# Loads of the small weights moved into the normalisation ahead, and the output stored by chunks

## The diff under test

Two new holders, `RouterWeights` and `LatentWeights`, own the routers' and the latent part's weights with a semaphore of their own; layer 0's two dense matrices go into the existing `DenseWeights`. All are issued by SyncE in the pair of normalisations ahead, behind the gain and shift; the router's load stands ahead of the expert weights'. `route` and `latent_and_mlp` lose their SyncE part. The last `experts` stores each 512-token chunk of `x` as its final sum is done, and waits for the four stores in its own block; the block with the single store is gone. The holders' semaphores are cleared when the feed-forward part ends, which adds three clears and barriers behind layer 0's, one behind layer 2's and one behind layer 3's.

```diff
+class RouterWeights:
+    def __init__(self, nc, ctx, name, w, b, E):
+        sem = stage_semaphores(nc, ctx, name)
+        self.w = ctx.enter_context(nc.sbuf_tensor(f"{name}_w", [P, E], F32))
+        self.b = ctx.enter_context(nc.sbuf_tensor(f"{name}_b", [P, E], F32))
+        self.w_in = sem("w_in")
+        self.arrays = (w, b)
+        self.loaded = 16 * (1 + (b is not None))
+    def load(self, sp):
+        w, b = self.arrays
+        sp.dma_start(self.w[:, :], w).then_inc(self.w_in, 16)
+        if b is not None:
+            sp.dma_start(self.b[:, :], b.partition_broadcast(P)).then_inc(self.w_in, 16)
+class LatentWeights:
+    def __init__(self, nc, ctx, name, u_t, u, v, gamma, E):
...
+        self.loads = [(self.uv[:, 0, :], u), (self.uv[:, 1, :], v), (self.u_t[:, :], u_t), (self.gamma[:, :], gamma)]
@@ normalise_twice
-            if next_weights is not None:
-                next_weights.load(sp)
+            for holder in next_weights:
+                holder.load(sp)
@@ route
-        @block.sync
-        def _(sp):
-            sp.dma_start(w[:, :], w_dram).then_inc(w_in, 16)
-            if b_dram is not None:
-                sp.dma_start(b[:, :], b_dram.partition_broadcast(P)).then_inc(w_in, 16)
...
-            pe.wait_ge(w_in, 16 * n_loads)
+            pe.wait_ge(w_in, router.loaded)
@@ latent_and_mlp
-        @block.sync
-        def _(sp):
-            sp.dma_start(w[:, :], router).then_inc(route_in, 16)
-            sp.dma_start(b[:, :], router_b.partition_broadcast(P)).then_inc(route_in, 16)
-            sp.dma_start(w1[:, :], w1_dram).then_inc(mlp_in, 16)
-            sp.dma_start(w2[:, :, :], w2_dram).then_inc(mlp_in, 16)
-            for dst, src in ((uv[:, 0, :], u_dram), (uv[:, 1, :], v_dram), (u_t[:, :], u_t_dram),
-                             (gamma[:, :], gamma_dram)):
-                sp.dma_start(dst, src).then_inc(latent_in, 16)
@@ experts, SyncE, behind the loads of the gates
+            if result is not None:
+                for c in range(CH):
+                    at = slice(c * CW, (c + 1) * CW)
+                    sp.wait_ge(x_ready, c + 1)
+                    sp.dma_start(result[:, at], x[:, at]).then_inc(stored, 16)
+                sp.wait_ge(stored, 16 * CH)
@@ block_stack, layer 0 (layers 2 and 3 alike, with (router, weights))
+                router = RouterWeights(nc, held, "router0", a["l0_router"], a["l0_router_b"], 64)
+                dense = DenseWeights(nc, held, "dense0", a["l0_w1"], None, a["l0_w2"], None)
+                latents = LatentWeights(nc, held, "latents0", a["l0_u_t"], a["l0_u"], a["l0_v"], a["l0_gamma"], 64)
+                normalise_twice(nc, psum, "norm0f", x, xn, router_in, mean_w, pick, 1e-5, a["l0_ln_g"], a["l0_ln_b"],
+                                (router, dense, latents))
...
-        stored = ctx.enter_context(nc.semaphore("stored"))
-        with nc.Block() as block:
-            @block.sync
-            def _(sp):
-                sp.dma_start(out, x[:, :]).then_inc(stored, 16)
-                sp.wait_ge(stored, 16)
```

More of the change, by code:

```diff
@@ L124, in __init__, with load @@
         self.w_in = sem("w_in")
-        self.loads = [(self.w1[:, :], w1), (self.w2[:, :, :], w2), (self.b1[:, :], b1), (self.b2[:, :], b2)]
+        self.loads = [(self.w1[:, :], w1), (self.w2[:, :, :], w2)]
+        if b1 is not None:
+            self.loads += [(self.b1[:, :], b1), (self.b2[:, :], b2)]
+    def load(self, sp):
+        for dst, src in self.loads:
+            sp.dma_start(dst, src).then_inc(self.w_in, 16)
+class RouterWeights:
[6 more added lines that the diff above has]
+        self.loaded = 16 * (1 + (b is not None))
+    def load(self, sp):
+        w, b = self.arrays
[4 more added lines that the diff above has]
+    def __init__(self, nc, ctx, name, u_t, u, v, gamma, E):
+        sem = stage_semaphores(nc, ctx, name)
+        self.u_t = ctx.enter_context(nc.sbuf_tensor(f"{name}_u_t", [P, E], F32))
+        self.uv = ctx.enter_context(nc.sbuf_tensor(f"{name}_uv", [E, 2, P], F32))
+        self.gamma = ctx.enter_context(nc.sbuf_tensor(f"{name}_gamma", [P, 1], F32))
+        self.w_in = sem("w_in")
+        self.loads = [(self.uv[:, 0, :], u), (self.uv[:, 1, :], v), (self.u_t[:, :], u_t), (self.gamma[:, :], gamma)]
     def load(self, sp):
@@ L242, in _, with normalise_twice @@
                                             ALU.mult).then_inc(unit_ready, 1)
-def normalise_twice(nc, psum, name, src, first, second, mean_w, pick, eps, gain, shift, next_weights=None):
+def normalise_twice(nc, psum, name, src, first, second, mean_w, pick, eps, gain, shift, next_weights):
     H = CW // 2
@@ L1509, in _, with route @@
                                                ALU.add, ALU.add).then_inc(x_ready, 1)
-def route(nc, psum, name, t, w_dram, b_dram, E, gates_t, ident, kind):
+def route(nc, psum, name, t, router, E, gates_t, ident, kind):
     with ExitStack() as ctx:
@@ L1523, in route @@
         sem = stage_semaphores(nc, ctx, name)
-        w = sb("w", [P, E])
-        b = sb("b", [P, E])
+        w, b, w_in = router.w, router.b, router.w_in
         logits = sb("logits", [P, TT, E])
@@ L1538, in route @@
         expert = sb("expert", [P, E])
-        w_in = sem("w_in")
         expert_ready = sem("expert_ready")
@@ L1548, in route @@
         turned_out = sem("turned_out")
-        n_loads = 1 + (b_dram is not None)
         block = ctx.enter_context(nc.Block())
-        @block.sync
-        def _(sp):
-            sp.dma_start(w[:, :], w_dram).then_inc(w_in, 16)
-            if b_dram is not None:
-                sp.dma_start(b[:, :], b_dram.partition_broadcast(P)).then_inc(w_in, 16)
         @block.gpsimd
@@ L1583, in link @@
                 dve.wait_ge(step, count[0])
-            dve.wait_ge(w_in, 16 * n_loads)
+            dve.wait_ge(w_in, router.loaded)
             for i in range(TT):
                 dve.wait_ge(logit_ready, i + 1)
-                if b_dram is None:
+                if router.arrays[1] is None:
                     ins = nc.vector.tensor_copy(logits[:, i, :], psum[:, i % 4, 0:E])
@@ L1633, in _, with latent_and_mlp @@
             nc.scalar.activation(t2[:, :, :], t1[:, :, :], ACT.Exp).then_inc(act_out, 1)
-def latent_and_mlp(nc, psum, name, xn, t, x, ident, router, router_b, w1_dram, w2_dram, u_t_dram, u_dram, v_dram,
-                   gamma_dram):
+def latent_and_mlp(nc, psum, name, xn, t, x, ident, router, dense, latents):
     E, HB = 64, 4
@@ L1649, in latent_and_mlp @@
         sem = stage_semaphores(nc, ctx, name)
[L1651 to L1654, removed]
+        w, b, route_in = router.w, router.b, router.w_in
+        w1, w2, mlp_in = dense.w1, dense.w2, dense.w_in
+        u_t, uv, gamma, latent_in = latents.u_t, latents.uv, latents.gamma, latents.w_in
         hidden = sb("hidden", [P, HB, CW])
-        u_t = sb("u_t", [P, E])
-        uv = sb("uv", [E, 2, P])
-        gamma = sb("gamma", [P, 1])
         squares = sb("squares", [E, 2, P])
@@ L1681, in latent_and_mlp @@
         mixed = sb("mixed", [E, CH, CW])
-        route_in = sem("route_in")
-        mlp_in = sem("mlp_in")
-        latent_in = sem("latent_in")
         logit_ready = sem("logit_ready")
@@ L1853, in _, with experts @@
             add_latent(CH - 1)
-def experts(nc, psum, name, t, residual, gates_t, gates_dram, weights, x, kind):
+def experts(nc, psum, name, t, residual, gates_t, gates_dram, weights, x, kind, result=None):
     E, HB = 8, 4
@@ L1893, in experts @@
         x_ready = sem("x_ready")
+        stored = sem("stored")
         b_ready = sem("b_ready")
@@ L2147, in block_stack @@
             narrow_layer(0, a["l0_wq"], a["l0_wk"], a["l0_bq"], a["l0_bk"], None, None, heads, True)
[L2148 to L2151, removed]
+            with nc.sbuf_tensor("router_in0", [P, S], F32) as router_in, ExitStack() as held:
+                router = RouterWeights(nc, held, "router0", a["l0_router"], a["l0_router_b"], 64)
[3 more added lines that the diff above has]
+                                (router, dense, latents))
+                latent_and_mlp(nc, psum, "ffn0", xn, router_in, x, ident, router, dense, latents)
             narrow_layer(1, a["l1_wq"], a["l1_wk"], a["l1_bq"], a["l1_bk"],
@@ L2175, in block_stack @@
             weights = ExpertWeights(nc, held, "experts2", a["l2_w1"], a["l2_b1"], a["l2_w2"], a["l2_b2"], 4)
-            normalise_twice(nc, psum, "norm2f", x, xn, t, mean_w, pick, 1e-5, a["l2_gamma"], a["l2_beta"], weights)
-            route(nc, psum, "route2", t, a["l2_gate"], None, 8, gates_t, ident, "probs")
+            router = RouterWeights(nc, held, "router2", a["l2_gate"], None, 8)
+            normalise_twice(nc, psum, "norm2f", x, xn, t, mean_w, pick, 1e-5, a["l2_gamma"], a["l2_beta"],
+                            (router, weights))
+            route(nc, psum, "route2", t, router, 8, gates_t, ident, "probs")
             experts(nc, psum, "moe2", t, xn, gates_t, dram("gates2_dram", (8, S)), weights, x, "gelu")
```

(15 more changed lines are left out.)

## What the kernel has to compute

```python
x = x + attention(layernorm(x))
# layer 0: x_flat = layernorm(x)
r = clip(_layernorm(x_flat, ln_g, ln_b) @ router_W.T + router_b, -10, 10)   # 64 experts
phi, idx = top_k(softplus(r), 8)
Z = phi / (sum(phi) + EPS) * tanh(sum(phi))
dyn = einsum((einsum(x_flat, unit_rows(raw_U)[idx]) * Z), unit_rows(raw_V)[idx]) * gamma
x = x + gelu(x_flat @ W1.T) @ W2.T + dyn
# layer 1: a plain two-matrix MLP
# layers 2 and 3: t = norm(layernorm(x)); gates = top 2 of 8 from t @ gate_w (+ gate_b)
y = sum(gate[e] * (act(t @ w1[e] + b1[e]) @ w2[e] + b2[e]) for e in range(8))
x = x + layernorm(x) + y
```

## Where the time went without the edit

| what | value |
|---|---|
| time, median of 3 runs | 4311.85 us (4306.65 to 4313.66) |
| the profiled execution: own time, span | 4309.18 us, 4307.3 us |
| TensorE, VectorE, ScalarE busy | 88%, 79%, 62% |
| mean granted TensorE clock | 0.942 |
| SyncE's waits at line 36 (barriers between blocks) | 12.8 us in 31 waits, the longest 0.7 us |
| a 256 KB transfer from SBUF to DRAM (`k<-proj_parts`, 12 of them) | 2.1 us from issue to landing, median |
| first load of layer 0's input, four of 256 KB (`x<-in_x_t`) | 3.7 us from issue to landing, median |

### One profiled run, no edit

How to read it: one execution, slowest core, us unless ns; L and a number is a source line. 1 busy time by engine, 2 the same in 40 slices (tenths; PEclk the granted TensorE clock), 3 DMA queues, 4 the chain that set the end, 5 groups by cost and what they waited for, 6 DMA issues and landing times. The chain is left out here.

```text
span 4307.3 us, 74226 instructions
## 1 busy us (share of the span) xinstructions
PE 3808.1 (88%) x30090; PEld 1337.5 (31%) x30090; DVE 3399.3 (79%) x3555; ACT 2663.3 (62%) x4847; POOL 405.2 (9%) x315
## 2 busy tenths in 40 slices
PE   5888888788888887899999999999889788888889
PEld 2222223222222232233333333333244222222243
DVE  6999993699999546698988889898411499999465
ACT  2999995269999821345445444545433279999734
POOL 1000000100000024000000000000012200000035
PEclk6999998889999988899999999999889789999989
DMA  2000000210000010000000000000121200000111
GB/s 66 2 5 5 2 5 10 60 15 5 2 5 5 9 52 7 1 6 6 11 6 6 6 11 6 6 11 6 50 47 32 45 11 5 2 5 5 34 48 42
DMA packets 54767, 71.27 MB, mean 17 GB/s; under 512 B 20608, under 2 KB 32528, under 8 KB 53776
## 3 DMA queue, kind: packets, MB, share of 16 engines
q1 hardware_dynamic: 53856, 65.40, 5.9%
q10 hardware_dynamic: 576, 1.18, 0.1%
HBM read 55.41 MB, written 8.00 MB: 15 GB/s over the span
## 5 line engine op out<-in xcount | busy, mean ns | idle before, releaser
L874 DVE TENSOR_REDUCE att_tile_max<-psum 128x2 f32<-128x1024 f32 x1536 | 1746.3, 1220 | 39.1 <-PE psum L722 38.9
L858 ACT ACTIVATE att_probs<-psum 128x512 f32<-128x512 f32 x3072 | 1630.8, 597 | 113.8 <-PE psum L734 77.9
L753 PE MATMUL psum<-att_probs,v_ext 128*32 128x256 f32 x12288 | 985.2, 393 | 29.1 <-ACT att_o_sb L843 29.1
L1355 ACT ACTIVATE att_probs<-psum,exp_scale 128x512 f32<-128x512 f32 x1024 | 620.6, 689 | 573.1 <-PE psum L1252 573.0
L722 PE MATMUL psum<-k_all,q_all 24*128 24x512 f16 x3072 | 627.2, 406 | 246.2 <-DVE att_tile_max L874 186.7
L1374 DVE TENSOR_REDUCE att_tile_max<-psum 128x2 f32<-128x1024 f32 x512 | 627.2, 1225 | 191.0 <-PE psum L1233 182.5
L734 PE MATMUL psum<-q_all,k_all 26*128 26x512 f16 x3072 | 676.8, 388 | 3.6
L1403 DVE TENSOR_TENSOR att_sums<-att_sums,att_probs 128x1024 f32<-128x1024 f32 x448 | 559.2, 1251 | 21.8 <-ACT att_probs L1355 21.7
L1269 PE MATMUL psum<-att_probs,att_v_all 128*64 128x512 f32 x2048 | 495.4, 605 | 0.0
L722 PEld LDWEIGHTS psum<-k_all,q_all 24*128 24x128 f16 x3072 | 145.7, 91 | 929.1 <-DVE att_tile_max L874 840.5
L753 PEld LDWEIGHTS psum<-att_probs,v_ext 128*32 128x32 f32 x12288 | 244.8, 108 | 381.7 <-issue 314.4
(11 more groups left out here) (319 smaller groups left out, 2865.7 us busy)
## 6 DMA issues: line engine op xcount, KB each, us to landing
moe_gate<-gates_dram SPq DMA_DIRECT2D x64, 256.0 KB, 3.2
att_inverse_all<-inv SPq DMA_DIRECT2D x64, 128.0 KB, 3.0
experts_w<-in_l_w SPq DMA_DIRECT2D x24, 256.0 KB, 5.8
k_all<-k SPq DMA_DIRECT2D x36, 96.0 KB
q_all<-q SPq DMA_DIRECT2D x36, 96.0 KB
k<-proj_parts SPq DMA_DIRECT2D x12, 256.0 KB, 2.1
q<-proj_parts SPq DMA_DIRECT2D x12, 256.0 KB, 2.3
att_inverse_all<-inv SPq DMA_DIRECT2D x36, 64.0 KB
```

What stands on the lines that cost most here:

```text
L753: mm = nc.tensor.matmul(psum[32 * j:32 * j + 32, O_BANK, at], v_ext[:, kt, 4 * g + j, :], probs[:, 4 * (s % SLOTS) + j, at], start=kt == 0 ...
L858: nc.scalar.activation(probs[:, 4 * (s % SLOTS) + j, :], psum[:, bank(("score", s, j)), :], ACT.Exp, scale=float(8 ** -0.5) / HALF_SCALE * ...
L874: nc.vector.tensor_reduce(tile_max[:, (p // TT) % 2, j0:j0 + 2, i // CH, i % CH], psum[:, 2 * (n % 2):2 * (n % 2) + 2, :], AX.X, ALU.max). ...
L1355: nc.scalar.activation(probs[:, 4 * (s % SLOTS) + j, :], psum[:, bank(("score", s, j)), :], ACT.Exp, scale=exp_scale).then_inc(ring_taken, 1)
```

## A guess before measuring

Only loads issued at three stage starts hold TensorE back there, ahead of dependent chains. 8.4 + 1.8 - 1.7 = 8.5 us takes 4311.85 to about 4303.3 us, expected between 4298 and 4309.

## Timing with the edit

The edit hardly moved the run time (-0.21%).

The changed kernel takes 4299.84 us (median of 20 runs, 4295.85 to 4303.17) where the kernel before takes 4309.05 us (20 runs, 4305.45 to 4315.31): 9.2 us less, a ratio of 0.9979 with a 95% interval of 0.9972 to 0.9985. The forecast was 4303.3 us, a fall of 8.5 us.

A forecast was written before the change was run, and what follows sets the result against it.

The forecast's parts named there:

- The waits themselves: TensorE waiting for the router's loads at the stage starts of layers 0, 2 and 3: 3.9, 1.5 and 3.0 us removed.
- the sum: The three waits removed at the stage starts, all passing through to the kernel's time: 8.4 us.
- The forecast's way to a slower time: Added barriers cost 1.3 us each and TensorE runs longer at the lower clock: about 4314 us; slower by over 0.2%: 0.04.
- The added barriers: Four added clears and barriers, three behind layer 0 and one behind layer 2: about 0.4 us each, 1.7 us lost.
- The end: Last sum to span's end, 6.0 us before: 0.1 us wait, 2.5 us transfer, 1.6 us clears; gain 1.8 us.

## Review

### Why the prediction was right, and which terms were off

**The main cause.** Before, TensorE stood idle at the start of three stages until a small load issued in that very stage had landed; the change loads these weights during the normalisation ahead, and the engine is released by the barrier. With only these three waits put back into the changed kernel, by a second load of the routers that nothing reads, the time went from 4299.84 to 4309.66 us, against 4309.95 us for the kernel before in the same runs: a fall of 0.3 us was left of 9.2 us.

**The waits themselves, said to be worth 3.9, 1.5 and 3.0 us in layers 0, 2 and 3: right.** TensorE's idle time at the three starts fell by 4.05, 1.75 and 2.75 us. The work between the barrier at the start and the next stage, or the third dense sum in layer 0, tells what passed through; behind that sum layer 0 differs between executions without a change. The columns are the two kernels of the change and four others: the kernel before with the chunked store alone; layer 0's part of the change alone; the changed kernel with the holders of a stage sharing one clear; and the changed kernel with the three waits put back.

| stretch (us) | before | after | store alone | layer 0 alone | one clear | wait put back |
|---|---|---|---|---|---|---|
| layer 0, start to third dense sum | 41.30 | 37.41 | 41.30 | 37.39 | 37.40 | 41.51 |
| layer 2, routing to first expert product | 21.82 | 19.54 | 21.85 | 22.04 | 18.72 | 21.91 |
| layer 3, the same | 22.34 | 18.48 | 22.65 | 22.85 | 17.47 | 22.56 |
| gap behind layer 0 | 0.89 | 2.32 | 0.89 | 2.32 | 1.54 | 2.19 |
| gap behind layer 2's experts | 1.35 | 2.18 | 1.35 | 1.80 | 1.34 | 2.19 |
| last sum to end of span | 5.99 | 4.04 | 3.67 | 5.53 | 3.89 | 4.08 |
| median time; the last four beside 4309.95 for the kernel before | 4309.05 | 4299.84 | 4308.25 | 4308.00 | 4297.99 | 4309.66 |

Layer 0 gave 41.30 - 37.41 = 3.9 us, as forecast. The Trainium skill's page "DMA: Bandwidth & Descriptors", in its rules for kernel authors, says to issue a transfer early and to wait on its semaphore late, so that its fixed cost overlaps with compute; the trace agrees, with TensorE's idle time falling from 5.88 to 1.83 us.

**What the sum left out: the routings gained more than their waits.** Layer 2 gave 2.3 us where the wait was 1.5, and layer 3 gave 3.9 where it was 3.0. The forecast kept the products with the router as long as they were. They start after a shorter idle time and at the higher clock (in layer 3 the first 1.0 us was granted 0.96, the rest 0.50, where all of it was at 0.50 before), and last 6.3 and 6.1 us in place of 7.0 and 7.0. So the three starts are worth 3.89 + 2.28 + 3.86 = 10.0 us, not 8.4. The forecast's way to a slower time was that each added barrier costs 1.3 us and that TensorE, starting earlier, runs longer at the lower clock in each stage. In the two routings the clock went the other way. In layer 0 it happened in part: the products with the router got 0.9 us shorter, but the dense products behind them then ran at the lower clock for 5.2 us (742.90 to 748.10, granted 0.50) where it had been 3.4 us (747.60 to 751.00, granted 0.52). So TensorE's first wait for ScalarE behind them ended 18.91 us after the first product, and 18.83 us before the change, and only the 3.9 us of the wait came through.

**The added barriers, said to cost 0.4 us each, 1.7 us in all: too little.** The mean wait of SyncE at a barrier is not the price of a clear and its barrier. Three more behind layer 0 cost 1.43 us, and one more behind layer 2 cost 0.83 us: 2.3 us, still well under the 1.3 us each of the slower case. With the holders of each stage sharing one clear these gaps fell to 1.54 and 1.34 us.

**The end, said to gain 1.8 us: right.** The stretch from the last sum to the end of the span was put at 4.2 us and measured 4.04 us, a gain of 1.95 us; with the chunked store alone, and one clear fewer, it was 3.67 us. With the single store kept and only layer 0's loads moved it was 5.53 us, so that about 0.5 us of the gain is no more than one execution against another. How the 4.04 us divide between the transfer and the three clears, put at 2.5 and 1.6 us, was not measured.

Together 10.0 + 1.95 - 2.3 = 9.7 us by these stretches, beside 9.2 us by the medians. The spans of the two profiled executions differ by 8.5 us: in the changed kernel's, layer 0 behind the third dense sum was 2.6 us shorter (14.84 against 17.48 us), and the stages elsewhere took 3.9 us longer. Neither is shown to be the change's: the kernel with shared clears, with the same early loads, took 17.48 us in the first place, and in layer 1's attention, where 2.0 of the 3.9 us lie, 704.4 us, like the 704.3 us of the kernel before. The forecast of 8.5 us less came close partly by luck, because the missing 1.6 us at the routings and the 0.6 us too little at the barriers have opposite signs. The forecast time, 4303.3 us, lies 3.5 us above the measured one; 2.8 us of that is its starting value, 4311.85 us from 3 runs, where 20 runs gave 4309.05 us.

### What to carry to other kernels

Where an engine's idle time at a stage start ends on a load of the same stage, and all work behind it hangs on that load, moving the load into the stage ahead gives the idle time less what the barrier alone takes; look at the rate of the products behind it as well, since a shorter idle time can start them at the higher clock. Count what the new owner of the buffers costs at its end: semaphores of holders that live equally long can share one clear and one barrier. A last store that is split can go out right behind the last sum, with the clears that used to stand before it now behind it: here 5.99 us from the last sum to the end became 4.04 us.

### What the runs showed of the hardware

In the starts of the router products TensorE's level went with the idle time ahead of it, with one exception. In the 11 starts of a router product after 3.58 to 6.33 us of idle time, over the kernel before and three others, the stretch took 6.96 to 7.09 us at a granted clock of 0.50 where it was read. In the 7 starts after 1.50 to 2.85 us it took 4.88 to 6.99 us; six of them were under 6.7 us, and one, after 2.11 us, lasted 6.99 us at a mean of 0.51. The idle time does not decide alone: after the same 2.29 us, six dense products of layer 0 took 2.67 us at 1.00 in the changed kernel and 4.38 us at 0.61 in the one with layer 0's part of the change alone. The Trainium skill's page "TensorE: Matmul & The Clock Gate", under "What's actually happening", says that the gate is closed to half the rate by default and opened by activity, and that in one kernel the number of products at the lower clock varies from run to run. The runs agree with the last point: the first eight product instructions of layer 2's second normalisation, after 2.83 and 2.84 us of idle time, lasted 5.16 us at 0.71 in the kernel before and 6.46 us at 0.57 in the one with the chunked store alone, whose code up to there is the same.

A single execution therefore carries differences of 1 to 2 us in a stage that no change caused, as in these two pairs. What a change gives was read here from a stretch that agreed between several kernels, to some tenths of a microsecond.

That the gap behind layer 2's experts was 1.80 us in one kernel and 1.34 to 1.35 us in three others with the same number of clears was not explained.
